# Seven hat units in place of four, their second pair in a piece of its own, its ramps on VectorE

## The chip, the cores and the metric

The kernel runs on one core of a Trainium2 chip. The metric is the device time of one execution in microseconds.

## The reference: what is computed

One layer of an audio tower over 128 sequences of 750 frames with 64 channels. A tokenizer with deformable taps makes 46 tokens of 16 frames each: an offset product gives for every tap a shift, and the tap's value is the linear interpolation of two frames around the shifted place. Attention with an additive tanh estimate and a top-2 mixture of eight experts follow.

```python
px = base[None] + dx                       # shifted place of each tap
x0 = jnp.floor(px); frac = px - x0
v0 = _gather_cols(xt, x0i, l); v1 = _gather_cols(xt, x0i + 1, l)
wy = jnp.maximum(0.0, 1.0 - jnp.abs(dy))
val = wy[:, None] * ((1.0 - frac)[:, None] * v0 + frac[:, None] * v1)
out = jnp.einsum('bckw,dck->bwd', val, w_def) + b_def
...
h = tok(x); h = h + attn(layernorm(h)); h = h + ffn(layernorm(h))
```

The interpolation can be had in two ways: gather the two frames by an indirect DMA and weigh them, or multiply the whole sequence by a matrix of hats, max(0, 1 - |px - l|), one row for each frame l, one column for each tap.

## The kernel before

The 128 sequences go in 16 units of eight batches. In a plain unit six batches (three pairs, GP = 3) are gathered and two are done by hats. In the units of the tuple FULLER (line 14: 0, 4, 8, 12) only two pairs are gathered and four batches are done by hats. Below, such a unit is a hat unit; its hat batches are b = 0 and 1 (the first pair, tiles XN, PXB, WYB, there in every unit) and b = 2 and 3 (the second pair, XNE, PXE, WYE, single buffers).

Gathered pairs: POOL issues 12 indirect DMAs a pair (`gathers`, L386), DVE weighs them (`combine`: product L644, sum L645, transpose L649) into VT.

Hat batches: SP writes the places to HBM (`write_positions`, p0) and reads them back to all partitions (`spread_positions`, q0: PXB and WYB, and in a hat unit PXE and WYE); `load_rows` (y0) loads the frames XN (and XNE). For each batch and each half of the frames, ACT makes |px - l| in HT (`distances`, three instructions, L445) and then the hat by Relu(1 - .) over 128x2208 (`values`, L455). PE multiplies with the frames into bank 0 (`dense`, 24 matmuls a half, 48 in the trace, since an fp32 matmul is two passes there; L853), and DVE takes each finished batch out with its row weights (`dense_out`, two instructions, L671). HT has two tiles, one for each half; bank 0 holds one batch at a time. When VT is full, PE makes the tokens (b3, L795), and DVE adds the position table (L685).

Nothing is scheduled at run time. Each engine runs its own list of pieces (ORDER) once a step, in program order, and waits on semaphores. A step s works on several units at once: AHEAD and SHIFTED say by how many units a piece runs ahead of s. On the lists, n0 to n7 on PE and n0 to n3 on DVE are the hat products and their dense_out, h0 to h3 and k0 to k11 on ACT the distances and hats of batches 0 to 3 (even numbers distances, odd ones hats), c0 to c2 on DVE the combines, f, g and d the expert products of the units behind, r and m the attention and norms. SP's list is a queue like the others: y0 w0 p0 q0 x0 e0 e1 e2 d9, where x0 loads XT (1.5 MB) for a later unit.

Of the kernel before, what the change touches and what calls it, by code (L numbers as in the profile page):

```python
# [10 lines left out]
NB = 8  # L11
GB = 6
UNITS = B // NB
FULLER = (0, 4, 8, 12)
LP = 768
WP = LP // K
NG = 4
# [36 lines left out]

AHEAD = {"m": 0, "e": 0, "r": -1, "f": -2, "g": -2, "d": -2, "c": 1, "b": 1, "n": 1, "h": 2, "k": 1, "a": 3, "p": 3,
         "q": 3, "y": 3, "x": 4, "w": -1}
SHIFTED = {
# [5 lines left out]
ORDER = {  # L63
    "tensor": ("fs m1 r7 n1 f0 r8 ds d8 m2 r9 f1 m3 n2 r10 m4 f2 n3 d0 m5 m51 f3 n4 m52 d1 r11 n5 f4 "
               "d2 f5 r12 d3 n6 n7 f6 b3 d4 f7 a3 d5 a4 d6 d7 m0 n0").split(),
    "scalar": ("k0 fs r7 k1 f0 k2 r9 f1 m3 k3 k4 m41 m4 k5 f2 k6 m5 m51 k7 k8 f3 k9 m52 f4 k10 k11 f5 h0 r12 "
               "h1 h2 f6 h3 f7 a3 r6 a4 m0").split(),
    "vector": ("n3 g5 r14 b3 g6 r6 g7 a4 d8 r7 c0 m1 r8 n0 m2 g0 c1 m3 g1 m4 r10 g2 c2 n1 g3 n2 r11 g4 r12 r13").split(),
    "sync": ("y0 w0 p0 q0 x0 e0 e1 e2 d9").split(),
}  # L70

ORDERS = {
    -3: {**ORDER, "sync": ("y0 x0 p0 q0").split()},
    -2: {**ORDER, "scalar": ("a3 a4 h0 h1 h2 h3").split(), "sync": ("x0 y0 p0 q0").split()},
}
# [21 lines left out]
def audio_tower(nc, x, turned, consts, pw, est, shares, out):  # L97
    fp32, bf16, i32 = mybir.dt.float32, mybir.dt.bfloat16, mybir.dt.int32
    ALU, ACT, AX = mybir.AluOpType, mybir.ActivationFunctionType, mybir.AxisListType

    ctx = ExitStack()
    with ctx:
# [3 lines left out]
        def sem(name):  # L106
            return ctx.enter_context(nc.semaphore(name))
# [44 lines left out]
        h0 = [sb(f"h0{p}", [128, NB, S]) for p in range(2)]  # L152
# [49 lines left out]
        def cols(t):  # L202
# [65 lines left out]
        def _(sp):  # L268
# [18 lines left out]
            def spread_positions(m, h):  # L287

                u = 2 * m + h
                sp.wait_ge(pw_out, 2 * 16 * (u + 1))  # L290
                sp.dma_start(PXB[h][:, :], pw[bass.ds(u, 1), 1, 1].broadcast_to([128, NG * WP * 8])).then_inc(px_in[h], 16)
                wy = pw[bass.ds(u, 1), 0, 1].rearrange("a (g n) -> g a n", g=NG)
                for g in range(NG):
                    sp.dma_start(WYB[h][32 * g:32 * g + 32, :], wy[g].broadcast_to([32, WP * 8])).then_inc(wy_in[h], 16)
                if u in FULLER:
                    v = fuller_before(u)
                    if v:
                        sp.wait_ge(dense_read, dense_before(FULLER[v - 1] + 1))
                    sp.dma_start(PXE[:, :], pw[bass.ds(u, 1), 1, 0].broadcast_to([128, NG * WP * 8])).then_inc(pxx_in, 16)
                    wy = pw[bass.ds(u, 1), 0, 0].rearrange("a (g n) -> g a n", g=NG)  # L300
                    for g in range(NG):
                        sp.dma_start(WYE[32 * g:32 * g + 32, :], wy[g].broadcast_to([32, WP * 8])).then_inc(wyx_in, 16)

            def load_rows(m, h):

                u = 2 * m + h
                if not (isinstance(m, int) and m == 0):
                    sp.wait_ge(dense_read, dense_before(u - 1))
                sp.dma_start(XN[h][:, :, :], x[bass.ds(NB * u + GB, 2), :].rearrange(
                    "b (p n) -> p b n", p=128)).then_inc(xn_in[h], 16)  # L310
                if u in FULLER:
                    v = fuller_before(u)
                    if v:
                        sp.wait_ge(dense_read, dense_before(FULLER[v - 1] + 1))
# [30 lines left out]
            def store(m, h):  # L345
# [49 lines left out]
        def _(act):  # L395
# [36 lines left out]
            def hats(b, half):  # L432
# [86 lines left out]
            def hidden(e):  # L519
                def piece(m, h):  # L520
# [30 lines left out]
        def _(dve):  # L551
# [77 lines left out]
            def combine(bp):  # L629
# [157 lines left out]
        def _(pe):  # L787
# [43 lines left out]
            def dense(b, half):  # L831
                def piece(m, h):
# [4 lines left out]
                    if half == 0:  # L837
# [250 lines left out]
```

## Time and profile before

| | us |
|---|---|
| device time, median of 3 runs | 782.76 |
| lowest and highest of them | 778.19 to 784.49 |
| the profiled execution | 781.99 |
| its span, first to last instruction | 780.2 |

PE is TensorE, PEld its weight loads, DVE VectorE, ACT ScalarE, POOL GpSimd, SP the engine that issues most DMAs. The clock of PE was granted at 0.962 of full speed on average (full is 2.4 GHz). Unit u can be followed by its b3, the 16 matmuls of L795: between the starts of two neighbouring b3 lies one unit's share of every engine's work. b3 of units 4 to 12 starts at 244.27, 283.40, 323.19, 362.98, 417.46, 456.32, 496.09, 535.88 and 588.76.

### The profile page before, as it was taken

Reading aid. Unit: us, or ns where it says so; the run is one execution under the profiler, and the core shown is the slowest. Engines: PE = TensorE matmul, PEld = TensorE weight load, DVE = VectorE, ACT = ScalarE, POOL = GpSimd, SP = SyncE. Lnnn points to the kernel's source line nnn. Section 1 sums busy time; section 2 is a strip of 40 time slices with the busy share of each in tenths; the row PEclk is TensorE's granted clock in tenths of the full one; section 3 lists DMA queues with packets and bytes.
Section 4 is the critical chain, followed back from the end, with each engine's and each line's share of the span. In section 5 each row is a group of like instructions: output and inputs, shape, how many; then the busy total and the mean of one; then the engine's idle time right before and its main releaser. Section 6 shows DMA issues by size and latency. Waiting matters only on the chain.

```text
span 780.2 us, 18068 instructions
## 1 busy us (share of the span) xinstructions
PE 688.0 (88%) x7000; PEld 415.1 (53%) x7000; DVE 513.8 (66%) x1304; ACT 613.0 (79%) x1064; POOL 515.5 (66%) x540
## 2 busy tenths in 40 slices
PE   3457876789988999999998999999989999999897
PEld 1234544454644656565654747474745656565454
DVE  3321956566653878787844879797935879686753
ACT  2797896676988979797998879797999798873442
POOL 4777777777777677777775777777776777740000
PEclk9789999898999999999999999999999999999999
DMA  7842544574724637484725546484625553412023
GB/s 244 313 166 73 185 120 149 175 234 117 229 54 130 217 100 256 110 265 139 263 58 158 182 146 210 130 294 111 244 58 167 179 168 105 147 34 95 20 90 99
DMA packets 55734, 121.63 MB, mean 156 GB/s; under 512 B 27360, under 2 KB 38368, under 8 KB 53472
## 3 DMA queue, kind: packets, MB, share of 16 engines
q1 hardware_dynamic: 38464, 85.50, 31.2%
q0 software_dynamic: 16896, 34.64, 17.2%
q8 instruction: 55, 0.90, 0.5%
q10 hardware_dynamic: 288, 0.34, 0.1%
q14 instruction: 31, 0.25, 0.1%
HBM read 115.75 MB, written 4.67 MB: 154 GB/s over the span
## 4 chain that ended last, share of the span: by engine, by line
PE 52%; POOL 19%; ACT 14%; issue 8%; DMA 3%; DVE 3%; SPq 0%; ACTq 0%; POOLq 0%; DVEq 0%
POOL G L386 19%; PE bank L853 10%; PE bank L965 9%; PE bank L977 8%; PE bank L795 7%; ACT HT L445 5%; ACT HT L455 5%; PE bank L813 2%; PE bank L881 2%; PE bank L889 2%; PE bank L869 2%; PE bank L930 2%; PE bank L896 1%; PE bank L947 1%; PE bank L984 1%
## 5 line engine op out<-in xcount | busy, mean ns | idle before, releaser
L386 POOL DMA_INDIRECT G<-in_x,idx x528 | 513.4, 972 | 177.1 <-issue 158.2
L445 ACT ACTIVATE HT<-PXB,c_near 128x736 f32<-128x736 f32 x192 | 173.0, 967 | 1.4 <-PE bank L853 1.0
L455 ACT ACTIVATE HT<-HT 128x2208 f32<-128x2208 f32 x80 | 163.4, 2042 | 0.9
L853 PE MATMUL bank<-HT,XN 128*32 128x184 f32 x3072 | 138.9, 331 | 14.8 <-ACT HT L455 14.0
L853 PEld LDWEIGHTS bank<-HT,XN 128*32 128x32 f32 x3072 | 96.5, 112 | 58.9 <-issue 32.9
L965 PE MATMUL bank<-Z,c_experts 128*128 128x376 f32 x288 | 122.5, 509 | 0.0
L524 ACT ACTIVATE HE<-bank,c_mats 128x376 f32<-128x376 f32 x128 | 73.0, 570 | 54.8 <-PE bank L965 54.3
L977 PE MATMUL bank<-GE,c_experts 128*128 128x376 f32 x256 | 107.0, 509 | 7.1 <-DVE GE L760 7.1
L760 DVE TENSOR_TENSOR GE<-HE,CB 128x376 f32<-128x376 f32 x128 | 69.2, 543 | 55.4 <-ACT HE L524 45.2
L644 DVE TENSOR_TENSOR G<-G,bank 128x1536 f32<-128x1536 f32 x44 | 77.0, 1749 | 26.5 <-DMA G<-in_x,idx 26.0
L795 PE MATMUL bank<-VT,c_mats 128*128 128x380 f32 x256 | 88.2, 499 | 2.9 <-DVE VT L671 1.4
L795 PEld LDWEIGHTS bank<-VT,c_mats 128*128 128x128 f32 x256 | 50.2, 198 | 39.3 <-issue 5.6
L965 PEld LDWEIGHTS bank<-Z,c_experts 128*128 128x128 f32 x288 | 50.6, 194 | 37.7 <-issue 16.7
L977 PEld LDWEIGHTS bank<-GE,c_experts 128*128 128x128 f32 x256 | 43.6, 190 | 48.7 <-DVE GE L760 17.8
L853 PE MATMUL bank<-HT,XNE 128*32 128x184 f32 x768 | 38.9, 358 | 16.0 <-ACT HT L455 14.5
L498 ACT ACTIVATE SC<-SC,smx 47x47 f32<-47x47 f32 x128 | 40.7, 324 | 4.9 <-DVE smx L709 4.9
L649 DVE STREAM_TRANSPOSE VT<-VAL 128x768 f32<-128x768 f32 x44 | 43.0, 978 | 1.5
L445 ACT ACTIVATE HT<-PXE,c_near 128x736 f32<-128x736 f32 x48 | 43.9, 987 | 0.0
L645 DVE TENSOR_TENSOR VAL<-G 128x768 f32<-128x768 f32 x44 | 42.2, 958 | 1.5
L853 PEld LDWEIGHTS bank<-HT,XNE 128*32 128x32 f32 x768 | 26.5, 121 | 30.4 <-ACT HT L455 14.9
L697 DVE TENSOR_TENSOR TH<-hq,bank 128x1128 f32<-128x1128 f32 (+1 forms) x32 | 41.5, 1303 | 0.6
L685 DVE TENSOR_TENSOR h<-bank,pe_b 128x92 f32<-128x92 f32 x48 | 9.2, 247 | 48.6 <-PE bank L795 48.6
(128 smaller groups left out, 856.1 us busy)
## 6 DMA issues: line engine op xcount, KB each, us to landing
CB<-shares SPq DMA_DIRECT2D x32, 752.0 KB
XT<-in_turned SPq DMA_DIRECT2D x15, 1536.0 KB
PXB<-pw SPq DMA_DIRECT2D x16, 768.0 KB
G<-in_x,idx POOLq DMA_INDIRECT x528
XN<-in_x SPq DMA_DIRECT2D x16, 384.0 KB, 4.0
WYB<-pw SPq DMA_DIRECT2D x64, 48.0 KB
PXE<-pw SPq DMA_DIRECT2D x4, 768.0 KB
out<-OUTS SPq DMA_DIRECT2D x16, 188.0 KB, 7.0
```

The source lines that it names most:

```text
L386: pool.indirect_dma_start(out=G[h][:, col, :], out_offset=None, in_=x.rearrange("b (l c) -> (b l) c", c=C), in_offset=bass.IndirectOffsetO ...
L445: act.activation(HT[half][:, c, :, :].rearrange("p g (n w) -> p g n w", n=4), src.rearrange("p (g n w i) -> p i g n w", g=NG, n=4, i=2)[:, ...
L455: act.activation(rows_, rows_, ACT.Relu, bias=1.0, scale=-1.0).then_inc(hat_ready, 1)
L524: act.activation(HE[e % 4][:, :], cols(up_bank(u, e + 1)), ACT.Relu, bias=cs["fb1"][:, e:e + 1]).then_inc(he_ready, 1)
L644: chain(dve.tensor_tensor(pairs, pairs, awp[:, k0:k0 + n, :].unsqueeze(3).broadcast_to([128, n, 2, C]), ALU.mult))
L645: dve.tensor_tensor(VAL[:, :, :], pairs[:, :, 0, :], pairs[:, :, 1, :], ALU.add).then_inc(g_free, 1)
L649: dve.transpose(VT[:, :, 96 * bp:96 * bp + 96].rearrange("p q (t i) -> p t q i", i=32), VAL[:, :, :].rearrange("p (t n) (c i) -> p t (n c) ...
L760: dve.tensor_tensor(GE[e % 4][:, :], HE[e % 4][:, :], CB[:, e, :], ALU.mult).then_inc(ge_ready, 1)
L795: mm = pe.matmul(bank[0][:, 0:TOK], wdef[:, q, :], VT[:, q, :], start=(q == 0), stop=(q == KP - 1))
L853: mm = pe.matmul(bank[0][32 * g:32 * g + 32, HW * c:HW * c + HW], rows_[:, bb, C * ch + 32 * c:C * ch + 32 * c + 32], HT[half][:, k, g, :] ...
L965: pe.matmul(cols(up_bank(u, k)), w1e[:, e, :], Z2[h][:, :], start=True, stop=True).then_inc(up_full, 1)
L977: pe.matmul(cols(4), w2e[:, e, :], HS[:, 0:COLS] if e == E else GE[e % 4][:, :], start=(e == E), stop=(e == E - 1)).then_inc(down_done, 1)
```

## The change

FULLER has seven units, 0, 2, 4, 6, 8, 10 and 12. The second pair's loads leave load_rows and spread_positions and make a piece of their own, `load_extra` (z0), one unit later than they were. On ACT the Relu pieces of batches 2 and 3 (k5, k7, k9, k11) are gone. In their place DVE makes min(|px - l| - 1, 0), the hat with its sign turned, by one tensor_scalar in place (`ramps`, j0 to j3), and dense_out of the second pair multiplies by -1 besides the row weight.

```diff
-FULLER = (0, 4, 8, 12)
+FULLER = (0, 2, 4, 6, 8, 10, 12)
...
-    "vector": ("n3 g5 r14 b3 g6 r6 g7 a4 d8 r7 c0 m1 r8 n0 m2 g0 c1 m3 g1 m4 r10 g2 c2 n1 g3 n2 r11 g4 r12 r13").split(),
-    "sync": ("y0 w0 p0 q0 x0 e0 e1 e2 d9").split(),
+    "vector": ("n3 g5 r14 b3 g6 r6 g7 a4 d8 r7 c0 m1 r8 n0 m2 g0 c1 m3 g1 m4 j0 r10 g2 n1 j1 c2 g3 j2 n2 r11 j3 g4 r12 r13").split(),
+    "sync": ("y0 w0 p0 q0 x0 z0 e0 e1 e2 d9").split(),
...
             def load_rows(m, h):
...
-                if u in FULLER:
-                    v = fuller_before(u)
-                    if v:
-                        sp.wait_ge(dense_read, dense_before(FULLER[v - 1] + 1))
-                    sp.dma_start(XNE[:, :, :], x[NB * u + GB - 2:NB * u + GB, :].rearrange(
-                        "b (p n) -> p b n", p=128)).then_inc(xnx_in, 16)
+
+            def load_extra(m, h):
+
+                u = 2 * m + h
+                if u not in FULLER:
+                    return
+                sp.wait_ge(pw_out, 2 * 16 * (u + 1))
+                if fuller_before(u):
+                    sp.wait_ge(dense_read, dense_before(FULLER[fuller_before(u) - 1] + 1))
+                sp.dma_start(XNE[:, :, :], x[NB * u + GB - 2:NB * u + GB, :].rearrange(
+                    "b (p n) -> p b n", p=128)).then_inc(xnx_in, 16)
+                sp.dma_start(PXE[:, :], pw[bass.ds(u, 1), 1, 0].broadcast_to([128, NG * WP * 8])).then_inc(pxx_in, 16)
+                wy = pw[bass.ds(u, 1), 0, 0].rearrange("a (g n) -> g a n", g=NG)
+                for g in range(NG):
+                    sp.dma_start(WYE[32 * g:32 * g + 32, :], wy[g].broadcast_to([32, WP * 8])).then_inc(wyx_in, 16)
...
                 def values(m, h):
                     u = 2 * m + h
-                    if b >= 2 and u not in FULLER:
-                        return
                     act.wait_ge(abs_ready, 3 * (2 * (dense_before(u) + b) + half + 1))
...
+            def ramps(b, half):
+                def piece(m, h):
+                    u = 2 * m + h
+                    if u not in FULLER:
+                        return
+                    dve.wait_ge(abs_ready, 3 * (2 * (dense_before(u) + b) + half + 1))
+                    rows_ = HT[half][:, :, :, :].rearrange("p c g n -> p (c g n)")
+                    dve.tensor_scalar(rows_, rows_, 1.0, 0.0, ALU.subtract, ALU.min).then_inc(ramp_ready, 1)
+                return piece
...
-                        ins = dve.tensor_tensor(dst[:, c], got[:, c], wy, ALU.mult)
+                        if b < 2:
+                            ins = dve.tensor_tensor(dst[:, c], got[:, c], wy, ALU.mult)
+                        else:
+                            ins = dve.scalar_tensor_tensor(dst[:, c], got[:, c], -1.0, wy, ALU.mult, ALU.mult)
...
-                    pe.wait_ge(hat_ready, 2 * (dense_before(u) + b) + half + 1)
+                    if b < 2:
+                        pe.wait_ge(hat_ready, 4 * u + 2 * b + half + 1)
+                    else:
+                        pe.wait_ge(ramp_ready, 4 * fuller_before(u) + 2 * (b - 2) + half + 1)
```

On DVE, in the step that makes the hats of unit 8, the rows from the end of the rstd chain (diag1) on (GE is an expert product weighted, VT<-bank0,WYB0 the dense_out of batch 1, VT<-bank0,WYE that of batch 2) read before:

```order
L614 TENSOR_TENSOR diag1<-c_place,ry 94x376
L760 TENSOR_TENSOR GE2<-HE2,CB 128x376
L671 TENSOR_TENSOR VT<-bank0,WYB0 128x4x46 x2
L760 TENSOR_TENSOR GE3<-HE3,CB 128x376
L671 TENSOR_TENSOR VT<-bank0,WYE 128x4x46 x2
L623 TENSOR_TENSOR Z20<-HC1,bank5 128x376
L760 TENSOR_TENSOR GE0<-HE0,CB 128x376
L725 STREAM_TRANSPOSE glT<-bank5 128x96
```

And now, where the rows HT<-HT are the second, third and fourth ramp (the first stands 11 rows ahead of the first row here, behind the pair sums and in front of the rstd chain):

```order
L613 TENSOR_TENSOR diag1<-c_place,ry 94x376
L772 TENSOR_TENSOR GE2<-HE2,CB 128x376
L681 TENSOR_TENSOR VT<-bank0,WYB0 128x4x46 x2
L659 TENSOR_SCALAR HT1<-HT1 128x2208
L772 TENSOR_TENSOR GE3<-HE3,CB 128x376
L659 TENSOR_SCALAR HT0<-HT0 128x2208
L683 SCALAR_TENSOR_TENSOR VT<-bank0,WYE 128x4x46 x2
L622 TENSOR_TENSOR Z20<-HC1,bank5 128x376
L659 TENSOR_SCALAR HT1<-HT1 128x2208
L772 TENSOR_TENSOR GE0<-HE0,CB 128x376
```

Each ramp has come between two pieces that were neighbours, dense_out of batch 2 behind the third of them.

On SP, in the step whose loads the hat unit 8 uses next (XT for unit 10, the estimate of unit 7), before; PXE and WYE of unit 8 stand one step earlier here, rows 81 and 82 of the queue against 91 for this PXB:

```order
L285 DMA pw<-off4 16x96 x2
L291 DMA PXB1<-pw 128x1536
L294 DMA WYB1<-pw 32x384 x4
L275 DMA XT<-in_turned 128x3072
L336 DMA est<-SQHC 32x6x47 x2
L343 DMA SC<-est 47x8x47
```

And now:

```order
L285 DMA pw<-off4 16x96 x2
L291 DMA PXB1<-pw 128x1536
L294 DMA WYB1<-pw 32x384 x4
L275 DMA XT<-in_turned 128x3072
L312 DMA XNE<-in_x 128x2x384
L314 DMA PXE<-pw 128x1536
L317 DMA WYE<-pw 32x384 x4
L337 DMA est<-SQHC 32x6x47 x2
L344 DMA SC<-est 47x8x47
```

Six issues have moved from the step before to the place between XT and the estimate.

On ACT, in the same step, from the hats of batch 1's second half on (HT<-PXE are distances of the second pair, HT<-HT the Relus, TH the tanh), before:

```order
L455 ACTIVATE HT1<-HT1 128x2208
L445 ACTIVATE HT0<-PXE,c_near 128x736 x3
L470 ACTIVATE V<-bank7 128x512
L475 ACTIVATE TH<-TH 128x1128
L455 ACTIVATE HT0<-HT0 128x2208
L524 ACTIVATE HE2<-bank2,c_mats 128x376
L445 ACTIVATE HT1<-PXE,c_near 128x736 x3
L475 ACTIVATE TH<-TH 128x1081
L492 ACTIVATE SQHC<-bank7 128x282
```

And now:

```order
L454 ACTIVATE HT1<-HT1 128x2208
L446 ACTIVATE HT0<-PXE,c_near 128x736 x3
L469 ACTIVATE V<-bank7 128x512
L474 ACTIVATE TH<-TH 128x1128
L523 ACTIVATE HE2<-bank2,c_mats 128x376
L446 ACTIVATE HT1<-PXE,c_near 128x736 x3
L474 ACTIVATE TH<-TH 128x1081
L491 ACTIVATE SQHC<-bank7 128x282
```

The Relus behind the second pair's distances are gone, so two distance blocks stand only an HE copy or a tanh apart.

## Rows read from the trace of the kernel before

**Rows 1.** The page's busy time: us (share of span) x instructions

```profile
PE 688.0 (88%) x7000; PEld 415.1 (53%) x7000; DVE 513.8 (66%) x1304; ACT 613.0 (79%) x1064; POOL 515.5 (66%) x540
```

**Rows 2.** Stretches between starts of b3; columns as in the first line

```profile
core 0: us, PE busy (x) PEld busy (x) DVE busy (x) ACT busy (x) POOL busy (x), PEclk, DMA share, GB/s
97.60:138.92 41.32, 28.70 (x344) 17.05 (x344) 24.71 (x58) 30.45 (x54) 31.57 (x33) 0.90 0.44 129
138.92:186.88 47.96, 41.38 (x382) 24.20 (x379) 32.42 (x83) 34.08 (x62) 36.62 (x38) 0.89 0.57 179
186.88:244.27 57.39, 51.56 (x581) 30.97 (x580) 29.43 (x81) 51.91 (x79) 43.42 (x46) 0.93 0.46 138
244.27:283.40 39.13, 39.13 (x389) 24.00 (x390) 31.37 (x79) 30.44 (x60) 28.56 (x30) 1.00 0.51 167
323.19:362.98 39.79, 38.94 (x390) 23.73 (x389) 32.45 (x81) 33.32 (x63) 30.34 (x32) 1.00 0.66 209
362.98:417.46 54.48, 49.30 (x582) 30.17 (x581) 31.00 (x84) 54.05 (x82) 41.41 (x43) 0.97 0.47 147
535.88:588.76 52.88, 47.66 (x581) 29.10 (x579) 30.58 (x83) 52.46 (x81) 40.39 (x42) 1.00 0.47 146
```

**Rows 3.** Groups by line: count | busy us, mean ns | idle before, releaser

```profile
L386 POOL DMA_INDIRECT G<-in_x,idx x528 | 513.4, 972 | 177.1 <-issue 158.2 <-DVE idx L584 18.9
...
L455 ACT ACTIVATE HT<-HT 128x2208 f32<-128x2208 f32 x80 | 163.4, 2042 | 0.9
...
L644 DVE TENSOR_TENSOR G<-G,bank 128x1536 f32<-128x1536 f32 x44 | 77.0, 1749 | 26.5 <-DMA G<-in_x,idx 26.0
L524 ACT ACTIVATE HE<-bank,c_mats 128x376 f32<-128x376 f32 x128 | 73.0, 570 | 54.8 <-PE bank L965 54.3
L760 DVE TENSOR_TENSOR GE<-HE,CB 128x376 f32<-128x376 f32 x128 | 69.2, 543 | 55.4 <-ACT HE L524 45.2 <-DMA CB<-shares 4.5 <-PE bank L977 4.2
...
L649 DVE STREAM_TRANSPOSE VT<-VAL 128x768 f32<-128x768 f32 x44 | 43.0, 978 | 1.5
...
L671 DVE TENSOR_TENSOR VT<-bank,WYE 128x184 f32<-128x184 f32 x16 | 4.9, 346 | 31.6 <-PE bank L853 31.5
```

**Rows 4.** Timeline of DVE, last gather of unit 2: start us, us, what

```profile
133.70 1.75 DVE L644 TENSOR_TENSOR G<-G,bank 128x1536 f32<-128x1536 f32 x1 [5.36 <-DMA G<-in_x,idx]
```

**Rows 5.** Timeline of PE, unit 8, hat matmuls: [idle before <-releaser]

```profile
397.64 2.08 PE L853 MATMUL bank<-HT,XNE 128*32 128x184 f32 x48 [0.62 <-DVE VT L671]
...
412.91 3.08 PE L853 MATMUL bank<-HT,XNE 128*32 128x184 f32 x48 [2.65 <-ACT HT L455]
```

**Rows 6.** Timeline of ACT, unit 8, third hat batch's first distances, a tanh

```profile
389.85 2.73 ACT L445 ACTIVATE HT<-PXE,c_near 128x736 f32<-128x736 f32 x3
...
392.96 1.13 ACT L475 ACTIVATE TH<-TH 128x1128 f32<-128x1128 f32 x1
```

**Rows 7.** Small DVE instructions by form, same columns

```profile
L582 DVE TENSOR_SCALAR rr<-px 128x24 f32<-128x24 f32 x1 | 0.4, 392 | 0.0
...
L583 DVE TENSOR_SCALAR rr<-rr 128x24 f32<-128x24 f32 x1 | 0.2, 178 | 0.0
...
L583 DVE TENSOR_SCALAR rr<-rr 128x12 f32<-128x12 f32 x1 | 0.2, 174 | 0.0
```

**Rows 8.** Timeline of SP, two transfers that the change concerns

```profile
342.86 0.60 SPq L299 DMA_DIRECT2D PXE<-pw  x1
...
380.64 0.42 SPq L275 DMA_DIRECT2D XT<-in_turned  x1
```

**Rows 9.** Stretches of 2 us behind that XT load, columns as rows 2

```profile
386.00:388.00 2.00, 2.00 (x51) 1.20 (x54) 1.97 (x2) 2.00 (x6) 1.70 (x2) 1.00 0.83 328
388.00:390.00 2.00, 2.00 (x47) 1.53 (x39) 1.93 (x4) 2.00 (x3) 1.39 (x3) 1.00 0.19 55
```

**Rows 10.** Timeline of DVE, unit 8, pair sums, end of the rstd chain

```profile
391.54 1.28 DVE L697 TENSOR_TENSOR TH<-hq,bank 128x1081 f32<-128x1081 f32 x1
...
394.77 0.56 DVE L614 TENSOR_TENSOR diag<-c_place,ry 94x376 f32<-94x376 f32 x1
```

More of the change, by code:

```diff
@@ L52 @@
 FIRST = ("near", "place")
-AHEAD = {"m": 0, "e": 0, "r": -1, "f": -2, "g": -2, "d": -2, "c": 1, "b": 1, "n": 1, "h": 2, "k": 1, "a": 3, "p": 3,
-         "q": 3, "y": 3, "x": 4, "w": -1}
+AHEAD = {"m": 0, "e": 0, "r": -1, "f": -2, "g": -2, "d": -2, "c": 1, "b": 1, "n": 1, "h": 2, "k": 1, "j": 2, "a": 3, "p": 3,
+         "q": 3, "y": 3, "z": 2, "x": 4, "w": -1}
 SHIFTED = {
@@ L65 @@
                "d2 f5 r12 d3 n6 n7 f6 b3 d4 f7 a3 d5 a4 d6 d7 m0 n0").split(),
-    "scalar": ("k0 fs r7 k1 f0 k2 r9 f1 m3 k3 k4 m41 m4 k5 f2 k6 m5 m51 k7 k8 f3 k9 m52 f4 k10 k11 f5 h0 r12 "
+    "scalar": ("k0 fs r7 k1 f0 k2 r9 f1 m3 k3 k4 m41 m4 f2 k6 m5 m51 k8 f3 m52 f4 k10 f5 h0 r12 "
                "h1 h2 f6 h3 f7 a3 r6 a4 m0").split(),
-    "vector": ("n3 g5 r14 b3 g6 r6 g7 a4 d8 r7 c0 m1 r8 n0 m2 g0 c1 m3 g1 m4 r10 g2 c2 n1 g3 n2 r11 g4 r12 r13").split(),
-    "sync": ("y0 w0 p0 q0 x0 e0 e1 e2 d9").split(),
+    "vector": ("n3 g5 r14 b3 g6 r6 g7 a4 d8 r7 c0 m1 r8 n0 m2 g0 c1 m3 g1 m4 j0 r10 g2 n1 j1 c2 g3 j2 n2 r11 j3 g4 r12 r13").split(),
+    "sync": ("y0 w0 p0 q0 x0 z0 e0 e1 e2 d9").split(),
 }
@@ L73 @@
     -3: {**ORDER, "sync": ("y0 x0 p0 q0").split()},
-    -2: {**ORDER, "scalar": ("a3 a4 h0 h1 h2 h3").split(), "sync": ("x0 y0 p0 q0").split()},
+    -2: {**ORDER, "scalar": ("a3 a4 h0 h1 h2 h3").split(), "sync": ("z0 x0 y0 p0 q0").split()},
 }
@@ L223, in audio_tower @@
         g_free, vt_ready, tok_full, h0_ready = (sem(n) for n in ("g_free", "vt_ready", "tok_full", "h0_ready"))
-        abs_ready, hat_ready, dense_full, dense_read = (
-            sem(n) for n in ("abs_ready", "hat_ready", "dense_full", "dense_read"))
+        abs_ready, hat_ready, ramp_ready, dense_full, dense_read = (
+            sem(n) for n in ("abs_ready", "hat_ready", "ramp_ready", "dense_full", "dense_read"))
         hc_full, sq_ready, hc_ready, var_full, diag_ready, rstd_full, z_ready = (
@@ L294, in spread_positions @@
                     sp.dma_start(WYB[h][32 * g:32 * g + 32, :], wy[g].broadcast_to([32, WP * 8])).then_inc(wy_in[h], 16)
-                if u in FULLER:
-                    v = fuller_before(u)
-                    if v:
-                        sp.wait_ge(dense_read, dense_before(FULLER[v - 1] + 1))
[L299 to L302, printed above, removed]
             def load_rows(m, h):
@@ L310, in load_rows @@
                     "b (p n) -> p b n", p=128)).then_inc(xn_in[h], 16)
[L311 to L314, printed above, removed]
-                    sp.dma_start(XNE[:, :, :], x[NB * u + GB - 2:NB * u + GB, :].rearrange(
-                        "b (p n) -> p b n", p=128)).then_inc(xnx_in, 16)
+            def load_extra(m, h):
[11 more added lines that the diff above has]
+                    sp.dma_start(WYE[32 * g:32 * g + 32, :], wy[g].broadcast_to([32, WP * 8])).then_inc(wyx_in, 16)
             def spread_shares(m, h):
@@ L351, in _ @@
             sp.dma_start(XT[:, :, RCOLS:XCOLS], turned[0, :, :, RCOLS:XCOLS]).then_inc(x_in, 16)
-            pieces = {"x0": load_x, "w0": spread_shares, "p0": write_positions, "q0": spread_positions, "y0": load_rows, "d9": store,
+            pieces = {"x0": load_x, "w0": spread_shares, "p0": write_positions, "q0": spread_positions, "y0": load_rows, "z0": load_extra, "d9": store,
                       "e0": write_estimate(0), "e1": write_estimate(1), "e2": read_estimate}
@@ L534, in _ @@
             pieces.update({f"{'hkkk'[b]}{4 * max(b - 1, 0) + 2 * half + i}": hats(b, half)[i]
-                           for b in range(4) for half in range(2) for i in range(2)})
+                           for b in range(4) for half in range(2) for i in range(2) if i == 0 or b < 2})
             pieces.update({f"f{e}": hidden(e) for e in range(E)})
@@ L772, in _ @@
             pieces.update({f"n{b}": dense_out(b) for b in range(4)})
+            pieces.update({f"j{2 * (b - 2) + half}": ramps(b, half) for b in (2, 3) for half in range(2)})
             pieces.update({f"g{e}": weighted(e) for e in range(E)})
```

## The prediction

> **What bounds the kernel now.** A hat unit is a unit of FULLER (four of its batches by hats, two pairs gathered), a plain unit has two by hats and three pairs gathered; unit u ends where its token product b3 starts on PE. I read the busy times first: PE is busy for 688 us of 780, ACT 613, POOL 515 [rows 1]. Shares alone mislead here, so next comes the table of stretches from one b3 to the next [rows 2]. It shows three regimes.
>
> From unit 5 on a plain unit takes 39.8 us, of which PE is busy for 38.9; just behind a hat unit it takes 39.1, all of it PE. These are bound by PE. A hat unit takes 54.5 (unit 8) and 52.9 (unit 12), in which ACT is busy for 54.1 and 52.5: bound by ACT, while PE has only 47.7 us of work (unit 12). Units 2, 3 and 4 (41.3, 48.0, 57.4 us) hold PE idle for 12.6, 6.6 and 5.8: there DVE waits for gathers (26 us of waits in front of the combine's product [rows 3]). The last gather of unit 2 is taken up at 133.70 after a wait of 5.4 [rows 4]. POOL needs (513.4 + 158.2) / 528 = 1.27 us for a gather [rows 3], so 36 gathers of a plain unit need 45.8 us, more than PE's 39.8: POOL starts as the bound. Over four units it has 132 gathers, 168 us, against PE's and ACT's 54.5 + 39.1 + 39.8 + 39.8 = 173, so after the second hat unit it keeps up and PE takes over.
>
> **What the change removes, adds and moves.**
>
> POOL: three pairs fewer, 36 gathers, 36 x 1.27 = 46 us. A hat unit and a plain one have 60 gathers, 76 us, against some 90 of PE: POOL stops being a bound.
>
> PE: three more units with four pieces of 24 matmuls (48 in the trace), about 2.05 us each [rows 5], 8.2 a unit, 25 in all, on the engine that bounds the plain units. Nothing leaves PE.
>
> ACT: four Relus of 2.04 [rows 3] leave each hat unit (8.2 of its 54.1), so with 45.9 ACT is no longer the bound there. Three new hat units bring 12 distances of 2.73 / 3 each [rows 6], 10.9 a unit; ACT then stays under PE.
>
> DVE: the new hat units lose a combine (1.75 product, 0.98 transpose, and a sum about as long: 3.7) and get four dense_out instructions of 0.35 [rows 3]; that these are now scalar_tensor_tensor for the second pair I price at nothing (both read PSUM and one tile; at the most 0.05 each, at the least the same below nothing). Each hat unit gets four ramps on 128x2208. No row shows one. Upper end: the two-input rows grow by (1749 - 543) / (1536 - 376) = 1.04 ns a column [rows 3], so 543 + 1832 x 1.04 = 2.45 us. Lower end: a tensor_scalar of 12 columns took 174 ns and one of 24 took 178 [rows 7], 0.33 ns a column, so 174 + 2196 x 0.33 = 0.9. The operation is the second row's, so I stay near it and take half of the two-input slope, 0.52 ns: 1.3 us. It does not run beside other work of its own chain: distances (ACT), ramp (DVE), matmul (PE) follow each other, and where ACT did two of the steps alone there is now one more hand-over into DVE's order, in front of the rstd chain and of dense_out.
>
> SP: the second pair's loads leave the step in which they were issued one unit early (PXE of unit 8 went out at 342.86, 47 us before its first use) and stand in the next step right behind XT, which goes out at 380.64 [rows 8]. The queue is full behind that XT until 388 (328 GB/s in 386 to 388, 55 in the next 2 us [rows 9]). Behind it now come XNE (0.39 MB), PXE (0.79 MB) and the four WYE: 1.18 MB at 328 GB/s are 3.6 us, so PXE has landed at 391.6 and, with half a microsecond until ACT sees it (my choice), is usable at 392.2. Its first use is ACT's third distance block, at 389.85 before [rows 6]. So a transfer that was free becomes a wait of 2.3 us; bounds 0 (it slips ahead of XT's tail) and 4 (it lands as slowly as the gathers allow). Queued behind that ACT instruction stand the V copy and both tanh, for which PE's estimate matmuls wait. The six issues themselves hold nobody: SP's next work is the estimate, 8 us later.
>
> **A hat unit, step by step**, in the times of unit 8, all before 389.85 unchanged. "Short" is an ACT or DVE instruction of about 0.5 [rows 3].
> - ACT: third distances 392.2 to 394.9; V copy, tanh (1.1 [rows 6]), one HE to 396.8; next distances to 399.5.
> - DVE: pair sums end at 392.8 [rows 10], then it waits for the distances. Ramp 394.9 to 396.2; rstd chain (2.6: from 392.8 to 395.3 in the trace [rows 10]) to 398.8; GE and dense_out of the second batch to 399.8; second ramp to 401.1.
> - PE: first piece of the new pair 399.9 to 401.9 (397.64 in the trace [rows 5]); 2.0 us of estimate, down and rstd matmuls; second piece 403.9 to 405.9.
> - ACT: distances 401.9 to 404.6, two short, the HE of f4 to 407.2, last distances to 409.8. DVE: GE, ramp to 406.9, dense_out to 407.5, normalize, last ramp 409.8 to 411.2.
> - PE: up and down products, third piece 409.1 to 411.1, fourth 411.2 to 413.2 (412.91 in the trace). DVE's gate logits and ranks go to 413.6, dense_out to 414.2, and b3 starts.
>
> That is 414.2 - 363.0 = 51.2 us for a hat unit: 3.3 less than unit 8, 1.7 less than unit 12, 11.4 more than the plain unit that it replaces. What is late next is PE's wait for the first piece.
>
> **The start.** Unit 2 becomes a hat unit with two gathered pairs. Its second pair is the 84th gather, 12 x 1.27 = 15.2 before the 96th of [rows 4]: 118.5. Combine 3.7, pair sums 2.6, then the chain above from the pair sums to b3 (392.8 to 414.2, 21.4) less eight expert products that do not exist in that unit yet. (Unit 2 has 28.7 us of PE, unit 5 has 39.1 [rows 2]; the difference is 18 products, 0.58 each; eight are 4.6.) That leaves 16.8: b3 at 141.6. Unit 3 then needs 39.8: its gathers (number 120) end at 133.7 + 24 x 1.27 = 164, before DVE wants them. b3 of unit 3 at 181.4 instead of 186.9: 5.5 us gained.
>
> **The sum**, against this run's span of 780.2: start -5.5; unit 4, 51.2 for 57.4, -6.2; units 6 and 10, plain before, +11.4 each; the plain units 7 and 11 come right behind a hat unit, -0.7 each; unit 8 -3.3; unit 12 -1.7; the others and the end unchanged. Together +4.7: span 784.9, and with the 1.8 us by which the profiled run (781.99) exceeds its span, 786.7. The run lies within the three timed ones (median 782.76).
>
> **A rule that speaks against the ramp.** A tensor_scalar of 24 columns took 392 ns while its twin took 178 [rows 7]: something held it for 0.2 us. The Trainium skill ("SBUF — State Buffer", section "Who interferes with whom") says that a tensor_scalar in its two-port mode takes a pair of ports that GpSimd uses too, and whoever comes second is blocked until the other is done. The row agrees with that in kind, though only for 0.2 us. By this rule POOL's 28 lost times of 1.3 us would still fit under the 14 us of slack per two units; DVE's own waits are the third rival below.
>
> **The rivals.**
> 1. The transfer is hidden and the ramps run beside PE's other pieces: PE alone bounds a hat unit, its 47.7 [rows 2] plus half a microsecond, 48.2. Then five units save 3.0 more each: 786.7 - 15 = 772. For it: ACT has 8 us of room. Against it: PE cannot start the pair before dense_out has emptied the bank, and that stands behind the first ramp.
> 2. The relief at the start does not come (POOL is held up by ramps, or unit 2's longer chain eats it): 786.7 + 5.5 = 792.
> 3. Slower: a ramp takes 2.3 to 2.45 us, because it goes at one column a cycle or waits out a gather of 0.97 [rows 3] before its 1.3. DVE then delays rstd, GE and dense_out behind each ramp; in the schedule above the first, third and last ramp move b3 to 416.2, a hat unit to 53.2. Five units and unit 2 give +12: 799. It decides from a ramp of about 1.9 us. For it: the 392 ns. Against it: the slope of 0.33 ns.
>
> **How the numbers follow.** Forecast 0.36 (own range 782 to 791), rival 1 0.27, rival 2 0.07, rival 3 0.30. A change of 1% (7.8 us) is about what a measurement of this kernel can tell from none: faster is below 775, slower above 790.6. Faster gets all but a little of rival 1, 0.26; slower gets rivals 2 and 3 and a little of the forecast's upper end, less some of their lower ends, 0.36; the same 0.38. The range goes from rival 1 to rival 3: 770 to 800.
>
> **What would show it.** Right: hat units of 50 to 52 us, plain ones of 39.1, ACT waiting about 2 us for PXE in front of the third distances, ramps of 1.2 to 1.5 us, PE idle for about 2 us in front of the first XNE piece, b3 of unit 3 near 181, no DVE wait for gathers behind unit 2. Wrong: hat units below 49 or above 53, distances that start without a wait, ramps above 1.9, or a plain unit that no longer takes 39.

## The result and the profile after

| | before | after |
|---|---|---|
| device time, median, us | 782.6 | 817.0 |
| lowest and highest of 10 runs | 778.2 to 785.8 | 811.5 to 820.3 |
| the profiled execution | 781.99 | 815.29 |
| its span | 780.2 | 813.5 |

The ratio is 1.044 (95% interval 1.041 to 1.047): slower by 34 us, where 4 had been forecast and the range ended at 800.

The busy times of the page, which answer to [rows 1]:

```profile
PE 721.8 (89%) x7576; PEld 436.1 (54%) x7576; DVE 539.7 (66%) x1335; ACT 612.7 (75%) x1084; POOL 500.8 (62%) x504
```

PE is busy for 34 us more, though the three added hat units hold only 25 us of matmuls; ACT is as busy as before, POOL less. Where the loss lies is shown by the stretches from b3 to b3 (units 2, 3, 4, 5 and 8; the columns are those of [rows 2]):

```profile
96.48:149.93 53.45, 39.80 (x536) 24.54 (x536) 29.30 (x69) 41.26 (x68) 41.50 (x40) 0.87 0.45 136
149.93:188.35 38.42, 36.40 (x379) 22.01 (x380) 29.82 (x75) 30.70 (x58) 29.31 (x30) 1.00 0.55 172
188.35:243.31 54.96, 50.17 (x580) 30.29 (x579) 35.17 (x87) 45.22 (x78) 41.44 (x40) 0.94 0.50 163
243.31:282.45 39.14, 39.13 (x389) 24.00 (x390) 31.49 (x79) 31.76 (x60) 26.31 (x27) 1.00 0.52 165
376.01:431.22 55.21, 50.03 (x580) 30.20 (x579) 35.11 (x87) 45.26 (x78) 35.72 (x35) 0.94 0.50 159
```

A hat unit takes 55 us (54.5 to 55.6 between the b3 of units 4, 6, 8, 10 and 12 and the b3 before each), not less than with ACT's Relus [rows 2], although ACT now is busy for only 45 of them. PE's granted clock in it is 0.94; in the plain unit behind it 1.00, and that unit takes 39.1 as before. Unit 2 takes 53.5.

The groups of distances, ramps and gathers, as in [rows 3]:

```profile
L387 POOL DMA_INDIRECT G<-in_x,idx x492 | 498.8, 1014 | 222.2 <-issue 146.3 <-DVE idx L583 75.9
...
L446 ACT ACTIVATE HT<-PXE,c_near 128x736 f32<-128x736 f32 x84 | 75.0, 961 | 44.9 <-PE bank L869 20.8 <-DMA PXE<-pw 20.6 <-issue 3.5
...
L659 DVE TENSOR_SCALAR HT<-HT 128x2208 f32<-128x2208 f32 x28 | 37.0, 1323 | 42.2 <-ACT HT L446 42.2
```

A ramp takes 1.32 us, as forecast. The distances of the second pair sat behind 20.6 us of waiting for PXE. The waits in total, times and longest:

```profile
DVE HT L659 <- ACT HT L446: 42.2, 16, 5.6
...
ACT HT L446 <- DMA PXE<-pw: 20.6, 5, 6.1
...
DVE G L643 <- DMA G<-in_x,idx: 14.4, 3, 6.2
```

Five waits of up to 6.1 us for PXE (units 2, 4, 6, 8 and 12), none before; a sixth of 3.5 us, in unit 10, is the one that the group's row puts down to issue. For gathers DVE now waits 14 us instead of 26.

In unit 8, whose b3 to b3 stretch is 376.01 to 431.22, SP issues what it did in [rows 8], with PXE behind XT:

```profile
393.08 0.42 SPq L275 DMA_DIRECT2D XT<-in_turned  x1
...
394.04 0.48 SPq L314 DMA_DIRECT2D PXE<-pw  x1
```

and the first distances of the second pair on ACT (compare [rows 6]) start at

```profile
406.61 2.67 ACT L446 ACTIVATE HT<-PXE,c_near 128x736 f32<-128x736 f32 x3 [3.63 <-DMA PXE<-pw]
```

30.6 us into the unit, against 26.9 before. PE's timeline in the same unit, with what ended its idle time, in place of [rows 5]:

```profile
410.85 0.69 PE L946 MATMUL bank<-TH,c_mats 128*32 128x282 f32 x8 [2.25 <-ACT TH L474]
...
414.09 3.91 PE L869 MATMUL bank<-HT,XNE 128*32 128x184 f32 x48 [1.73 <-DVE VT L681]
...
420.65 2.08 PE L869 MATMUL bank<-HT,XNE 128*32 128x184 f32 x48
```

PE idles 2.25 us for a tanh that stood behind those distances on ACT, works for 1.5, and idles 1.7 for dense_out, which stood behind the first ramp. The piece that follows takes 3.9 us; the next, of the same size, 2.1. Over the two pieces the granted clock is 0.50 and 1.00, the slower (1.2 GHz) and the faster of its two levels:

```profile
414.09:418.00 3.91, 3.91 (x52) 2.56 (x56) 1.17 (x1) 1.00 (x2) 3.18 (x3) 0.50 0.25 52
420.65:422.73 2.08, 2.08 (x50) 1.53 (x49) 1.50 (x2) 0.84 (x3) 1.75 (x2) 1.00 0.23 63
```

Units 4 and 12 look like unit 8. In units 6 and 10 the clock had fallen already behind the first idle time, so that the work behind it (an estimate product and an expert product) is slow too, and little idle time is left ahead of the piece. Unit 6:

```profile
317.21 1.17 PE L946 MATMUL bank<-TH,c_mats 128*32 128x282 f32 x8 [2.18 <-ACT TH L474]
318.31 1.62 PE L981 MATMUL bank<-Z,c_experts 128*128 128x376 f32 x2
320.46 3.77 PE L869 MATMUL bank<-HT,XNE 128*32 128x184 f32 x48 [0.53 <-DVE VT L681]
```

### The profile page after: what moved, and what is told of

Same layout as the page of the kernel before. It is cut to its first block, busy times and chain, and to the rows that moved or that the text cites. A ratio compares the mean times of both kernels' runs of the same rounds, so it can differ in the third digit from the quotient of the medians.

```text
span 813.5 us, 19277 instructions
## 1 busy us (share of the span) xinstructions
PE 721.8 (89%) x7576; PEld 436.1 (54%) x7576; DVE 539.7 (66%) x1335; ACT 612.7 (75%) x1084; POOL 500.8 (62%) x504
## 4 chain that ended last, share of the span: by engine, by line
PE 60%; DMA 14%; ACT 10%; DVE 8%; issue 5%; SPq 3%; DVEq 0%; ACTq 0%
PE bank L869 16%; PE bank L808 9%; PE bank L981 9%; PE bank L993 8%; DMA PXE<-pw 8%; ACT HT L446 6%; PE bank L826 3%; PE bank L946 2%; PE bank L905 2%; DVE HT L659 2%; DMA XT<-in_turned 2%; DMA SC<-est 2%; SPq L294 2%; PE bank L897 2%; ACT HT L454 1%
## 5 line engine op out<-in xcount | busy, mean ns | idle before, releaser
L387 POOL DMA_INDIRECT G<-in_x,idx x492 | 498.8, 1014 | 222.2 <-issue 146.3
L454 ACT ACTIVATE HT<-HT 128x2208 f32<-128x2208 f32 x64 | 130.5, 2040 | 0.7
L523 ACT ACTIVATE HE<-bank,c_mats 128x376 f32<-128x376 f32 x128 | 72.9, 569 | 54.5 <-PE bank L981 53.9
L446 ACT ACTIVATE HT<-PXE,c_near 128x736 f32<-128x736 f32 x84 | 75.0, 961 | 44.9 <-PE bank L869 20.8
L772 DVE TENSOR_TENSOR GE<-HE,CB 128x376 f32<-128x376 f32 x128 | 69.0, 541 | 55.9 <-ACT HE L523 49.6
L808 PE MATMUL bank<-VT,c_mats 128*128 128x380 f32 x256 | 85.1, 485 | 4.5 <-DVEq L688 2.6
L869 PE MATMUL bank<-HT,XNE 128*32 128x184 f32 x1344 | 71.6, 374 | 14.3 <-DVE VT L681 10.5
L643 DVE TENSOR_TENSOR G<-G,bank 128x1536 f32<-128x1536 f32 x41 | 71.7, 1748 | 14.9 <-DMA G<-in_x,idx 14.4
L869 PEld LDWEIGHTS bank<-HT,XNE 128*32 128x32 f32 x1344 | 46.9, 127 | 42.0 <-DVE VT L681 15.8
L808 PEld LDWEIGHTS bank<-VT,c_mats 128*128 128x128 f32 x256 | 48.0, 190 | 39.7 <-DVEq L688 4.4
L659 DVE TENSOR_SCALAR HT<-HT 128x2208 f32<-128x2208 f32 x28 | 37.0, 1323 | 42.2 <-ACT HT L446 42.2
L648 DVE STREAM_TRANSPOSE VT<-VAL 128x768 f32<-128x768 f32 x41 | 40.1, 978 | 1.4
```

What stands on the lines that cost most here:

```text
L387: pool.indirect_dma_start(out=G[h][:, col, :], out_offset=None, in_=x.rearrange("b (l c) -> (b l) c", c=C), in_offset=bass.IndirectOffsetO ...
L446: act.activation(HT[half][:, c, :, :].rearrange("p g (n w) -> p g n w", n=4), src.rearrange("p (g n w i) -> p i g n w", g=NG, n=4, i=2)[:, ...
L523: act.activation(HE[e % 4][:, :], cols(up_bank(u, e + 1)), ACT.Relu, bias=cs["fb1"][:, e:e + 1]).then_inc(he_ready, 1)
L643: chain(dve.tensor_tensor(pairs, pairs, awp[:, k0:k0 + n, :].unsqueeze(3).broadcast_to([128, n, 2, C]), ALU.mult))
L659: dve.tensor_scalar(rows_, rows_, 1.0, 0.0, ALU.subtract, ALU.min).then_inc(ramp_ready, 1)
L808: mm = pe.matmul(bank[0][:, 0:TOK], wdef[:, q, :], VT[:, q, :], start=(q == 0), stop=(q == KP - 1))
```

## The experiments

Every run lists its median; the kernel before stood at 782.6 to 784.2 in the runs beside them.

**The loads in an early place.** Theory L: the late PXE is what costs.

```diff
-    "sync": ("y0 w0 p0 q0 x0 z0 e0 e1 e2 d9").split(),
+    "sync": ("y0 w0 z0 p0 q0 x0 e0 e1 e2 d9").split(),
```

> Only the place of the second pair's loads on SP changes: behind the expert shares and ahead of the positions and XT. Theory L (the late PXE makes ACT wait, PE idles and its clock falls): hat units go from 54.4-55.2 us to 49-50, unit 2 ends 8 us earlier, the median goes from 817 to 780-788; no wait for PXE, pieces of the second pair at about 2.05 us. Rival D (the ramps in DVE's order are what costs): hat units stay above 53, median above 808. Rival P (the three hat units' matmuls alone): hat units 48, the rest of the 34 us would have to be elsewhere, median 800 or more.

Measured: 784.4 (ratio to before 1.0025, 1.0001 to 1.0049). The same moments of unit 8 (from 365.64), SP, ACT and PE, and the stretches of units 7 and 8:

```profile
376.22 0.47 SPq L314 DMA_DIRECT2D PXE<-pw  x1
...
387.57 0.42 SPq L275 DMA_DIRECT2D XT<-in_turned  x1
```

```profile
392.68 2.73 ACT L446 ACTIVATE HT<-PXE,c_near 128x736 f32<-128x736 f32 x3
```

```profile
400.33 2.08 PE L869 MATMUL bank<-HT,XNE 128*32 128x184 f32 x48 [0.48 <-DVE VT L681]
```

```profile
326.67:365.64 38.97, 38.97 (x389) 23.84 (x390) 31.64 (x79) 31.56 (x60) 30.00 (x30) 1.00 0.54 171
365.64:414.85 49.21, 47.61 (x581) 29.31 (x580) 35.20 (x87) 45.37 (x78) 32.00 (x31) 1.00 0.54 173
```

PXE goes out 11 us ahead of XT. ACT starts the distances 27.0 us into the unit without a wait, PE idles 0.5, the first piece takes 2.1 us, the clock stays at 1.00 and a hat unit takes 49.2, five times within 0.02. Of the 34 us, 32.6 are gone by one word moved in a list. Rivals D and P fall. One expectation was missed: unit 2 still ends at 150.9; what makes it late is not the load alone.

**Before XT instead of behind it.** The step stays late; only the order with XT changes.

```diff
-    "sync": ("y0 w0 p0 q0 x0 z0 e0 e1 e2 d9").split(),
+    "sync": ("y0 w0 p0 q0 z0 x0 e0 e1 e2 d9").split(),
```

> Seven hat units, ramps on DVE; the second pair's loads stay in the late step but are issued just ahead of XT instead of just behind it. Theory L1 (what makes PXE late is the 1.5 MB of XT ahead of it in the queue): PXE lands about 4.5 us earlier than in the change, before ACT wants it; hat units 49-50.5 us, median 782-792. Rival L2 (the place in the step is too late on either side of XT): a wait for PXE of 2 us or more stays, hat units above 52.5, median above 802.

Measured: 787.9 (1.0047, 1.0028 to 1.0066). Unit 8, SP's two loads and the first distances of the second pair in it:

```profile
366.22:415.42 49.20, 47.60 (x581) 29.31 (x579) 35.20 (x87) 45.39 (x78) 32.01 (x31) 1.00 0.54 173
```

```profile
383.93 0.47 SPq L314 DMA_DIRECT2D PXE<-pw  x1
...
386.32 1.62 SPq L275 DMA_DIRECT2D XT<-in_turned  x1
```

```profile
393.25 2.75 ACT L446 ACTIVATE HT<-PXE,c_near 128x736 f32<-128x736 f32 x3
```

49.2 us again, and the distances start 27.0 us into the unit without a wait. So it is the 1.5 MB of XT ahead of PXE in the queue that made it late (L1), not the step in which it is issued.

**The Relus back on ACT, loads late.** The edit takes j0 to j3 out of DVE's list and puts k5, k7, k9 and k11 back; dense_out multiplies without the -1.

```diff
-... m4 j0 r10 g2 n1 j1 c2 g3 j2 n2 r11 j3 g4 r12 r13
+... m4 r10 g2 c2 n1 g3 n2 r11 g4 r12 r13
-... k3 k4 m41 m4 f2 k6 m5 m51 k8 f3 m52 f4 k10 f5 h0
+... k3 k4 m41 m4 k5 f2 k6 m5 m51 k7 k8 f3 k9 m52 f4 k10 k11 f5 h0
```

> Seven hat units and the late loads stay; the second pair's hats are again made by ACT (a Relu with a hat sign that is not turned) and dense_out is the plain product. Theory L: the wait for PXE stays and ACT, which also has 8.2 us more per hat unit, is the bound: hat units 57-59 us, median 830-845. Rival D: without ramps hat units fall below 54, median below 812.

Measured: 832.7 (1.064, 1.060 to 1.069). Unit 8:

```profile
388.08:445.79 57.71, 49.47 (x581) 29.98 (x579) 30.49 (x83) 54.36 (x82) 36.68 (x39) 0.97 0.49 157
```

A hat unit is 57.7 (55.5 to 59.1), with ACT busy for 54.4: the ramps were helping, and the wait for PXE adds to ACT's own bound.

**The Relus back on ACT, loads early.** The same edit on the kernel with the early loads.

> Seven hat units and the early loads, but the second pair's hats made by ACT's Relus and no ramps. Theory: ACT binds the hat unit as in the kernel before, 53-54.5 us, so 5 units lose about 4.5 each against the kernel with early loads and ramps (784.4): median 802-815. The mean of a gather on POOL falls from 1.02 us to 0.96-0.97, since nothing on DVE holds it up for the length of a ramp. Rival: the ramps only move the work (median within 6 us of 784) and the gathers' mean stays above 1.0.

Measured: 810.9 (1.032, 1.026 to 1.038). Unit 8, and POOL's gathers:

```profile
378.09:431.18 53.09, 47.82 (x582) 29.25 (x580) 30.48 (x83) 52.66 (x81) 33.31 (x35) 1.00 0.53 165
```

```profile
L387 POOL DMA_INDIRECT G<-in_x,idx x492 | 474.2, 964 | 242.8 <-issue 145.4 <-DVE idx L585 97.5
```

A hat unit is 53.1 five times, ACT busy for 52.7 of it: as in the kernel before. With seven hat units the ramps are worth 26.5 us by the medians, given early loads, and 23 us by the ratios to the kernel before (1.032 here, 1.0025 there). And a gather is 0.964 us without ramps where it was 1.023 with ramps and the same early loads: ramps cost POOL (1.023 - 0.964) x 492 / 28 = 1.0 us each (0.9 by the change's 1.014).

**Four hat units, ramps, loads early and late.** FULLER as before; the early run also has z0 in the place of the first experiment.

```diff
-FULLER = (0, 2, 4, 6, 8, 10, 12)
+FULLER = (0, 4, 8, 12)
```

> Four hat units as in the kernel before, ramps on DVE, loads in the early place. Theory L: hat units 49-50 instead of 53-54.5, the start and the plain units unchanged unless POOL binds: units 4, 8, 12 save about 4.5 each, median 765-775. Rival D: ramps cost as much as the Relus that they replace, median 778-788 or more.

Measured: 786.3 (1.0049, 1.0023 to 1.0075): theory L missed; the number is in rival D's range. Units 6, 7 and 8, and DVE's waits for gathers:

```profile
278.69:318.45 39.76, 38.94 (x389) 23.75 (x388) 32.18 (x81) 33.31 (x63) 30.33 (x31) 1.00 0.55 175
318.45:360.38 41.93, 39.09 (x390) 23.74 (x388) 32.36 (x81) 35.54 (x66) 31.91 (x33) 1.00 0.54 169
360.38:413.32 52.94, 49.01 (x581) 29.77 (x580) 35.09 (x87) 43.60 (x75) 40.83 (x40) 0.97 0.54 172
```

```profile
DVE G L643 <- DMA G<-in_x,idx: 42.5, 12, 6.9
```

The hat unit was not 49 but 52 to 56, the plain unit in front of it 41.2 and 41.9 (units 11 and 7), and DVE waits 42.5 us for gathers, against 26.0 [rows 3]. POOL binds, which theory L had only as a condition: 528 gathers, 16 ramps that hold them up, and hat units that had been POOL's time to catch up are now shorter. So the ramps did use up what they save, as rival D has it, but on POOL: in unit 8 DVE waits 4.5 us for its last gather, while ACT is busy for 43.6 of 52.9.

> Four hat units, ramps on DVE, loads in the late place as in the change. Theory L: hat units 54.5-55.5 as in the change, about 5.5 us each above the kernel with early loads, so a median of 782-790, and the difference to it times three hat units behind the start is 13-18 us. Rival D: no difference between the early and the late place (under 4 us).

Measured: 788.4 (1.0067, 1.0036 to 1.0097), inside theory L's range, but only 2.1 us above the early loads where 13 to 18 were expected: there rival D (under 4 us) was right. Units 7 and 8:

```profile
323.03:362.81 39.78, 38.95 (x390) 23.74 (x389) 32.29 (x81) 33.33 (x63) 30.32 (x31) 1.00 0.56 175
362.81:418.76 55.95, 50.55 (x581) 30.38 (x579) 35.67 (x87) 45.49 (x78) 43.58 (x41) 0.94 0.52 165
```

The late load makes the hat unit 55.9 as in the change, and POOL uses that time to catch up, so the plain units are 39.8 again. Where POOL binds anyway, the late load is nearly free; it decides only where POOL has been relieved.

**Fillers on PE.** Is the fall of the clock behind the wait a cost of its own? In the change as it is, PE gets matmuls of constants where it idles, into columns of bank 4 that nothing reads.

```diff
+            def filler(n):
+                for _ in range(n):
+                    pe.matmul(bank[4][:, 376:504], cs["wq"][:, :], cs["wk"][:, :], start=True, stop=True,
+                              skip_group_check=True)
...
+                    if a == 0 and u + 1 in FULLER:
+                        filler(8)
                     pe.wait_ge(th_ready, 2 * u + a + 1)
...
+                    if b == 2 and half == 0 and u > 0:
+                        filler(6)
                     if half == 0:
```

> The change as it is, with idle-time fillers on PE in the hat units: eight 128x128 matmuls of constants ahead of the first estimate product and six ahead of the second pair's first piece, into columns of bank 4 that nothing reads (about 2.0 and 1.5 us at full clock, where the change leaves PE idle for 2.3 and 1.7). The result is unchanged. Theory C (besides the wait itself, the fall of the granted clock behind it costs some 2 us a hat unit): the first piece of the second pair takes 2.05-2.1 us instead of 3.9, hat units go from 54.5-55.4 to 52.5-53.5, median 805-811. Rival W (all of the loss is waiting, and the long piece is an effect of late operands): the piece stays at 3.7-3.9, hat units do not get shorter, median 815-822.

Measured: 807.4 (1.033, 1.028 to 1.038). The expectation left out that the fillers' start also changes the expert sum in bank 4, so this run computes something else there. The next one has start=False, stop=False, which leaves the sum alone:

> The same fillers as in the run before, but adding into their unused columns instead of starting a sum there: the start there reached into the expert sum that stands in the same bank, so that run's expert sum was not the reference's. Here the whole computation is the reference's. Theory C: as there, hat units 52.5-53.5 us, first piece of the second pair 2.05-2.1 us, median 804-811. Rival (the shorter hat unit there came from the disturbed sum): hat units 54.4-55.4, median 815-820.

Measured: 809.8 (1.034, 1.031 to 1.037). Unit 8, and PE in it:

```profile
372.44:425.17 52.73, 51.00 (x610) 32.68 (x608) 35.31 (x87) 45.46 (x78) 33.68 (x33) 1.00 0.50 164
```

```profile
405.11 2.05 PE L939 MATMUL bank<-c_mats 128*128 128x128 f32 x16
407.39 0.69 PE L955 MATMUL bank<-TH,c_mats 128*32 128x282 f32 x8 [0.22 <-ACT TH L474]
...
408.75 1.50 PE L939 MATMUL bank<-c_mats 128*128 128x128 f32 x12
410.64 2.08 PE L871 MATMUL bank<-HT,XNE 128*32 128x184 f32 x48 [0.39 <-DVE VT L681]
```

PE works through the waits (28 passes of fillers, 3.6 us), the piece takes 2.1 us, and hat units take 52.7 to 53.8 (unit 8: 52.7) instead of 54.5 to 55.6. The granted clock of unit 8 is 1.00 instead of 0.94. The piece starts as late as without fillers (38.2 us into the unit, against 38.1), so what the fillers give back is the clock and not the wait. The whole gains 7.2 us by doing more work. So of the 5.8 us that a late hat unit costs above 49.2, some 3.9 are the wait and some 2 the clock behind it.

**Five hat units, ramps, loads early.** A balance of PE and POOL.

```diff
-FULLER = (0, 2, 4, 6, 8, 10, 12)
+FULLER = (0, 2, 5, 8, 12)
-    "sync": ("y0 w0 p0 q0 x0 z0 e0 e1 e2 d9").split(),
+    "sync": ("y0 w0 z0 p0 q0 x0 e0 e1 e2 d9").split(),
```

> Early loads, ramps on DVE, five hat units: 0, 2, 5, 8 and 12. If four hat units with ramps were bound by POOL (gathers 36 x 1.27 us and about 1 us lost per ramp) and seven by PE, five balance them: hat units 49-50, plain ones 39-40, median 768-776. Rival: POOL still binds the plain units (41 us or more), median 780-788.

Measured: 773.5 (0.987, 0.984 to 0.990): as expected, 1.3% below the kernel before. Units 7, 8 and 12, and DVE's last gather of unit 12:

```profile
314.49:354.32 39.83, 38.94 (x389) 23.73 (x388) 32.56 (x81) 33.42 (x63) 30.39 (x31) 1.00 0.54 174
354.32:403.52 49.20, 47.61 (x581) 29.31 (x579) 35.27 (x87) 45.37 (x78) 38.04 (x37) 1.00 0.56 181
522.05:576.66 54.61, 49.35 (x581) 30.27 (x579) 35.67 (x87) 45.72 (x78) 42.24 (x41) 0.97 0.53 170
```

```profile
548.60 1.75 DVE L643 TENSOR_TENSOR G<-G,bank 128x1536 f32<-128x1536 f32 x1 [3.39 <-DMA G<-in_x,idx]
```

Plain units 39.0 to 39.8, hat units 49.2, but unit 12, behind three plain ones, 54.6: there the gather is late again.

> The same with the hat units 0, 3, 6, 9 and 12. As before: 768-778 if POOL and PE are balanced; the start has two plain units in a row, so POOL may cost some us more there than with 0, 2, 5, 8, 12. Rival: 780-788.

Measured: 779.4 (0.992, 0.989 to 0.995). The later hat units are 49.2, but unit 3 takes 56.8, with a wait of 5.1 us for its last gather: so soon after the start POOL is behind. This is between the two expectations.

## Why the prediction was wrong

The wait that it named was there and was larger than its price; the slow clock behind that wait was not in its sum at all; and the gain at the start did not come. The result lies 17 us above the range.

- **The hat unit without the wait.** The schedule gave 51.2 with PXE 2.3 us late; without that wait it would have been about 49. The early loads show 49.2. PE's, ACT's and DVE's terms in it held: the ramp (1.3, measured 1.32), ACT's relief (45.4 busy, 45.9 forecast), the plain unit of 39.1 behind a hat unit. The 1.3 was a choice between bounds of 0.9 and 2.45, which the rows did not settle, so that it came out is partly luck.
- **The step that failed first: "a transfer that was free becomes a wait of 2.3 us".** In unit 8 ACT started 3.7 us later than before. PXE was issued and queued as foretold, but ACT could start 13.5 us behind XT's issue (406.61 - 393.08), where the schedule had 11.6 (392.2 - 380.64). Most of that is XT: the prediction has it through at 388, 7.4 us behind its issue, while its last packets end 8.3 us behind it in the trace before (388.95) and 8.7 us in the change (401.83). PXE's end 4.2 us after those (406.07), where 3.6 had been reckoned: its 1.18 MB leave out the four WYE (0.2 MB), which the trace has moving among them. As XT went out 0.6 earlier in the unit, the wait in unit 8 came out 1.4 above the value taken, inside the bounds (0 to 4). Five units: 7 us.
- **The step that was missing: what PE's idle time does to PE.** The schedule put the first piece at 2.0 us. It takes 3.7 to 3.9 in every late hat unit, at a granted clock of 0.50 to 0.54. The row that warned stood in the profile before: a piece of 3.08 us behind 2.65 us of idle time [rows 5], at a granted clock of 0.65; the prediction showed that row and priced every piece at 2.05. The fillers show it to be worth 2 us a unit, 10 in the five; with them hat units come to 53.1 on average.
- **The start: "5.5 us gained" was 1.3 lost.** Unit 3's b3 came at 188.2, not 181.4. Two terms failed. The second gather of unit 2 was taken up at 124.35, not 118.5, and the chain from the pair sums to b3 took 19 us instead of 16.8, with one piece at 3.9. Of the gather's 5.9 us, some 2.5 are POOL's: the 84th gather ends at 118.7, where it ended at 116.1 before and at 116.3 with early loads and Relus, so the four ramps of unit 0 held POOL up (below). The rest is the landing: DVE takes the gather up 5.6 us behind POOL's end of it, while XT and the second pair keep the DMA engines at 374 to 382 GB/s (118 to 124); before it was 1.9 us, at 67 to 100. That this traffic is the cause no run shows by itself. The early loads change nothing there (150.9). Rival 2, which had been given 7%, was right for the start.
- **The end** took 2.8 us more from b3 of unit 15 on, 2.4 of them in a stretch in which PE's expert products ran at the slow clock; the runs spread over 9 us, and this was not followed up.
- The sum: 784.9 forecast, +19 for five hat units (55.0 for 51.2), +6.8 for the start, +2.8 for the end: 813.5, as in the trace. Of the 19, the wait and the clock explain 17.
- **The rivals.** Rival 1 (772) held the right hat unit, nearly (49.2 for 48.2), under a condition that the change does not meet. Rival 3 (ramps above 1.9 us) fell: they took 1.29 to 1.49. It had the right sign for the wrong reason.
- **The rule against the ramp.** In unit 2 of the change, DVE's gather and ramps, and POOL's gathers beside them:

```profile
124.35 1.75 DVE L643 TENSOR_TENSOR G<-G,bank 128x1536 f32<-128x1536 f32 x1 [6.18 <-DMA G<-in_x,idx]
...
130.84 1.31 DVE L659 TENSOR_SCALAR HT<-HT 128x2208 f32<-128x2208 f32 x1
...
135.03 1.29 DVE L659 TENSOR_SCALAR HT<-HT 128x2208 f32<-128x2208 f32 x1
```

```profile
129.46 0.94 POOL L387 DMA_INDIRECT G<-in_x,idx  x1 [0.30 <-issue]
130.71 1.57 POOL L387 DMA_INDIRECT G<-in_x,idx  x1 [0.30 <-issue]
...
133.82 0.95 POOL L387 DMA_INDIRECT G<-in_x,idx  x1 [0.30 <-issue]
135.07 2.07 POOL L387 DMA_INDIRECT G<-in_x,idx  x1 [0.30 <-issue]
```

The gather issued at 130.71 took 1.57 us and that at 135.07 took 2.07, each with a ramp beside it (130.84 and 135.03); their neighbours took 0.94. So it is with all 28 ramps of the change: the gather beside each took 1.57 to 2.41 us, the ramp itself 1.29 to 1.49. The Trainium skill ("SBUF — State Buffer", "Who interferes with whom") says that, for a VectorE instruction in a two-port mode and GpSimd, the one that issues first has the ports and the other is blocked. The trace agrees that one of the two is blocked; that the first one wins it does not show, since by the recorded starts the gather loses whether it comes first (130.71) or second (135.07). For the instruction of 392 ns [rows 7] it was the other way: it ended at 14.73, together with a gather that had begun before it. The prediction looked for the price on DVE, where it was at most 0.2, and called POOL's share covered by slack. It is, in steady state with seven hat units; it is not at the start, nor with four hat units, where POOL became the bound.

So the change is two changes. Ramps on VectorE together with more hat units cost next to nothing against before (784.4) and are worth 23 to 26 us against the same units with Relus; the place of six DMA issues costs 33 us.

## What to carry to other kernels

A transfer that has been a unit early is not free to move behind a larger one on the same queue: count the bytes ahead of it, and the engine whose in-order list waits for it. On an engine whose clock falls when it idles, price a wait at the wait plus the slow work behind it, and look in the profile for an instruction that is twice as long behind a gap than elsewhere. And when work is moved to an engine that disturbs another, ask which of the two becomes the bound at another share of the work: with ramps and early loads, POOL held up four hat units, PE bound seven, and five came out fastest.

## What was not expected of the hardware

PE's granted clock fell to its slower level (1.2 GHz) in every one of five late hat units, behind idle times of about 2 us, and was back at 1.00 within the same unit. In units 4, 8 and 12 two idle times stood ahead of the slow piece (2.25 and 1.73 us in unit 8, with 1.5 us of work between them); in units 6 and 10 the work right behind the first, of 2.2 and 2.1 us, was slow already. 3.6 us of useless matmuls in their place made the kernel 7 us faster. A VectorE tensor_scalar over 128x2208 fp32 took the 1.3 us that had been forecast (0.6 ns a column); not expected was that each lengthened the gather beside it from 0.94 us by 0.6 to 1.5, while it was itself lengthened by 0.2 at the most.
